# Tokens of two mixture-of-experts layers placed and scattered batch by batch during the attention before them

### What does this kernel compute?

```python
B, S, D = 8, 256, 256                        # 2048 tokens of 256 numbers
x = x + xattn0(layernorm(x), ctx)            # 8 heads of 64
y = layernorm(x)
y = y + msa(layernorm1(y))                   # 16 heads of 16
x = x + y + moe0(layernorm2(y))              # 8 experts, hidden 1024, each token to its best one
x = x + xattn1(layernorm(x), ctx)            # one head of 256
z = layernorm(x)
p = softmax(z @ router_W + router_b)         # 15 experts, hidden 256
top_p, top_i = top_k(p, 3)                   # each token to its best three
x = x + relu(z @ sW1 + sb1) @ sW2 + sb2 + sum_k top_p[k] * expert[top_i[k]](z)
```

### What was edited?

The routing of most tokens moves out of the routing stages into the turns of the attention stage ahead of each. So that a token's slot needs no count of later tokens, the slots are no longer dense: each expert has a region of 2048 rows of its own in DRAM, and the slot is the expert's number times 2048 plus the token's rank. In the first routing 12 of 16 groups of 128 tokens are placed in the last turn with heads, 2 in the turn after it, and 2 remain for the routing stage. In the second, each turn of the cross-attention places one batch (2 groups, 6 scatters), for 6 of the 8 batches, and 4 groups (12 scatters) remain for the routing stage, where half of the shared layer's first products now come after the ranks. The loops of the cross-attention's turns are written out.

The templates now fill all regions, 9 and 16 DMAs in place of 2 and 4, spread in fives over the turns of the first cross-attention. The experts are found with VectorE's instructions for the eight largest of a row and their indices. The routing stage also works out the first row of every tile, and the experts' stage reads these rows from SBUF into registers of SP before each load; a row that is a template gets a place past the outputs by a minimum with a table. The second weights of the first experts are loaded one expert with each batch of the self-attention, where they came as four at its start and four in the routing stage; some of its buffers move to another part of SBUF for that.

```diff
-        m["zs0"] = scratch("zs0", [TILES0 * P, ZW0])
+        m["zs0"] = scratch("zs0", [E0 * B * S + P, ZW0])
...
-        m["zs1"] = scratch("zs1", [TILES1 * P, ZW])
+        m["zs1"] = scratch("zs1", [E1 * B * S + P, ZW])
...
-    def zero_slots(pool):
...
+    fills = [(m["zs0"], ZW0, e) for e in range(E0 + 1)] + [(m["zs1"], ZW, e) for e in range(E1 + 1)]
...
+    def fill_slots(pool, which):
+        for zs, width, e in which:
+            rows, k = (B * S, NT) if (zs.shape[0] - e * B * S) > P else (P, 1)
+            pool.dma_start(zs[e * B * S:e * B * S + rows, :].rearrange("(p t) d -> p t d", t=k),
+                           m["z"][:, 0:k, 0:width]).then_inc(m["zero_fill"], 16)
...
-            if isinstance(b, int) and b == 1:
-                zero_slots(pool)
+            if b > 0:
+                fill_slots(pool, fills[(b - 1) * 5:b * 5])
...
+def own_step(dve, r, *instructions):
+    for ins in instructions:
+        ins.then_inc(r["own"], 1)
+        r["done"] += 1
+    dve.wait_ge(r["own"], r["done"])
...
+def dve_best(dve, r, t0, t1):
+    n, top = t1 - t0, r["top"]
+    src = r["val"][:, 0:n, :] if r["which"] else r["lg"][:, t0:t1, :]
+    own_step(dve, r, *(dve.max(r["best"][:, i, :], src[:, i, :]) for i in range(n)))
+    own_step(dve, r, *(dve.max_index(r["at"][:, i, :], r["best"][:, i, :], src[:, i, :]) for i in range(n)))
+    own_step(dve, r, dve.tensor_copy(r["atf"][:, 0:n, :], r["at"][:, 0:n, 0:top]))
+def dve_choose(dve, r, m, t0, t1):
+    n, E, top = t1 - t0, r["E"], r["top"]
...
+    r["picks"] += 1
+    if r["which"] == 0:
...
+    oh, sel = (v[:, 0:n * top, :].rearrange("p (n k) e -> p n k e", k=top) for v in (r["oh"][r["picks"] % 2], r["sel"]))
+    own_step(dve, r, dve.tensor_tensor(oh, index, atf, ALU.is_equal))
+    own_step(dve, r, dve.tensor_reduce(r["ohb"][:, t0:t1, :], oh.rearrange("p n k e -> p n e k"), AX, ALU.max))
+    dve.nop().then_inc(r["oh_ready"], 1)
+    own_step(dve, r, dve.tensor_tensor(sel, oh, r["best"][:, 0:n, 0:top].unsqueeze(3).to_broadcast([P, n, top, E]), ALU.mult))
+    own_step(dve, r, dve.tensor_reduce(m["cw"][:, t0:t1, 0:E], sel.rearrange("p n k e -> p n e k"), AX, ALU.add))
+    own_step(dve, r, dve.tensor_tensor(sel, oh, r["jx"][:, 0:top].unsqueeze(1).unsqueeze(3).to_broadcast([P, n, top, E]),
+                                       ALU.mult))
+    own_step(dve, r, dve.tensor_reduce(r["dk"][:, 0:n, :], sel.rearrange("p n k e -> p n e k"), AX, ALU.add))
+    own_step(dve, r, dve.scalar_tensor_tensor(m["dest"][:, t0:t1, 0:E], r["dk"][:, 0:n, :], float(B * S),
+                                              m["tokens"][:, t0:t1].unsqueeze(2).to_broadcast([P, n, E]), ALU.mult, ALU.add))
+def dve_pos(dve, r, t0, t1, bank):
+    n, E = t1 - t0, r["E"]
+    r["places"] += 1
+    dve.wait_ge(r["rank_ready"], r["places"])
+    own_step(dve, r, dve.scalar_tensor_tensor(r["pos"][:, 0:n, :], r["jx"][:, 0:E].unsqueeze(1).to_broadcast([P, n, E]),
+                                              float(B * S), bank[:, 0:n * E].rearrange("p (n e) -> p n e", n=n),
+                                              ALU.mult, ALU.add))
+def dve_slots(dve, r, m, t0, t1):
+    n, E, top = t1 - t0, r["E"], r["top"]
+    pos = r["pos"][:, 0:n, :]
+    if r["which"] == 0:
...
+    own_step(dve, r, dve.tensor_reduce(r["slotf"][:, 0:n, :].rearrange("p n k -> p (n k)"), sel, AX, ALU.add))
+    own_step(dve, r, dve.tensor_copy(m["slots"][:, t0:t1, 0:top], r["slotf"][:, 0:n, :]))
+    dve.nop().then_inc(r["slots_ready"], 1)
...
+def pe_ranks(pe, r, m, nth, t0, t1, bank):
+    n, E, ohb = t1 - t0, r["E"], r["ohb"]
+    v = bank[:, 0:n * E].rearrange("p (n e) -> p n e", n=n)
+    pe.wait_ge(r["oh_ready"], nth + 1)
+    ins = pe.matmul(v, m["upper"][:, :], ohb[:, t0:t1, :], start=True, stop=(t1 == 1))
+    for t in range(t1 - 1):
+        lo = max(t + 1 - t0, 0)
+        ins = pe.matmul(v[:, lo:n, :], m["ones"][:, :], ohb[:, t:t + 1, :].to_broadcast([P, n - lo, E]),
+                        start=False, stop=(t == t1 - 2))
+    ins.then_inc(r["rank_ready"], 1)
+def pool_scatter(pool, r, m, nth, pairs):
+    width, zs = (ZW0, ZW)[r["which"]], m[f"zs{r['which']}"]
+    pool.wait_ge(r["slots_ready"], nth + 1)
+    for t, k in pairs:
+        r["scatters"] += 1
+        pool.indirect_dma_start(zs, bass.IndirectOffsetOnAxis(m["slots"][:, t, k:k + 1], 0), m["z"][:, t, 0:width], None)\
+            .then_inc(r["sent"], 16)
...
+            if isinstance(b, int) and b == B - 1 and s == 3:
...
+                pe_ranks(pe, ro, m, 0, *GA, f_ps)
+            if isinstance(b, int) and b == B and s == 5:
+                pe_ranks(pe, ro, m, 1, *GB, f_ps)
...
+            if isinstance(b, int) and b == B - 1 and s == 1:
+                ge(dve, t_dve, 2 * (B - 2))
+                dve_best(dve, ro, *GA)
+            if isinstance(b, int) and b == B - 1 and s == 2:
+                dve_choose(dve, ro, m, *GA)
+            if isinstance(b, int) and b == B - 1 and s == 4:
+                dve_place(dve, ro, m, *GA, f_ps)
+            if isinstance(b, int) and b == B and s == 0:
+                ge(dve, t_dve, 2 * (B - 1))
+                dve_best(dve, ro, *GB)
+                dve_choose(dve, ro, m, *GB)
+            if isinstance(b, int) and b == B and s == 5:
+                dve_place(dve, ro, m, *GB, f_ps)
...
+            if isinstance(b, int) and b == B - 1 and s >= 6:
+                ge(pool, t_pool, 2 * (B - 2))
+                pool_scatter(pool, ro, m, 0, [(s - 6, 0)])
+            if isinstance(b, int) and b == B and s == 3:
+                pool_scatter(pool, ro, m, 0, [(10, 0), (11, 0)])
+            if isinstance(b, int) and b == B and s == 12:
+                ge(pool, t_pool, 2 * (B - 1))
+                pool_scatter(pool, ro, m, 1, [(t, 0) for t in range(*GB)])
...
-            for e in range(E0 // 2):
-                sp.dma_start(w2v[:, e, :], a["w2"][e]).then_inc(m["w2_in"], 16)
...
+            for f in range(B):
+                sp_front(sp, f, f % 2)
+                sp.dma_start(w2v[:, f, :], a["w2"][f]).then_inc(m["w2_in"], 16)
...
+                for b in range(4):
+                    shared_h(pe, b)
+            pe_ranks(pe, r, m, nth, *last, ranks)
+            for t in range(NT):
+                ins = pe.matmul(counts[:, 0:E], m["ones"][:, :], r["ohb"][:, t, :], start=(t == 0), stop=(t == NT - 1))
+            ins.then_inc(r["rank_ready"], 1)
             if which == 1:
-                pe.wait_ge(slots_ready, 1)
+                for b in range(4, B):
+                    shared_h(pe, b)
+                pe.wait_ge(r["slots_ready"], nth + 1)
...
+                dve_shift(dve, r, *last)
+                dve_probs(dve, r, *last)
+            dve_best(dve, r, *last)
+            dve_choose(dve, r, m, *last)
+            dve_place(dve, r, m, *last, ranks)
+            dve.wait_ge(r["rank_ready"], r["places"] + 1)
+            own_step(dve, r, dve.tensor_tensor(cmp, counts[:, 0:E].unsqueeze(2).to_broadcast([P, E, NC]),
+                                               steps.unsqueeze(1).to_broadcast([P, E, NC]), ALU.is_gt))
...
+            own_step(dve, r, dve.tensor_copy(m["owner"][:, 0:tiles], own_f))
...
+            own_step(dve, r, dve.tensor_copy(m["row"][:, 0:tiles], row_f))
             if which == 1:
                 for b in range(B):
...
-            pool.wait_ge(m["zero_fill"], 16 * 6)
...
+            pool_scatter(pool, r, m, nth, [(t, k) for t in range(*last) for k in range(top)])
+            pool.wait_ge(r["sent"], 16 * NT * top)
...
+        dve.tensor_tensor(m["to"][:, j:j + 1], zt[:, u, bass.ds(e + DEST, 1)], m["spill"][:, v:v + 1], ALU.min)\
+           .then_inc(meta_ready, 1)
+    def tile_rows(engine, j, n):
+        return list(nc.values_load_multi_w_load_instructions(m["row"][0:1, bass.ds(j, n)], engines=[engine],
+                                                             min_val=0, max_val=E * NT * P)[1])
+    def load(sp, row, u):
+        sp.dma_start(zt[:, u, :], zs[bass.ds(row, P), :]).then_inc(z_in[u], 16)
...
+            row = tile_rows(mybir.EngineType.SP, 0, U)
             for j in range(U):
-                load(sp, j, j)
+                load(sp, row[j], j)
             if which == 0:
...
+                for j in range(-1, tiles - AHEAD):
+                    sp_step(sp, j, j % U, True)
+            else:
+                for j in range(-1, tiles - AHEAD):
+                    k = j + AHEAD
+                    if k % 4 == 0:
+                        row += tile_rows(mybir.EngineType.SP, k, min(4, tiles - k))
+                    sp_step(sp, j, j % U, True, row[k])
...
+            if 0 <= b - 3 < EARLY:
+                pe_ranks(pe, r, m, b - 3, 2 * (b - 3), 2 * (b - 3) + 2, vl_ps[:, 32:64])
...
+            if 0 <= b - 3 < EARLY:
+                dve_pos(dve, r, 2 * (b - 3), 2 * (b - 3) + 2, vl_ps[:, 32:64])
...
+            if 0 <= b - 2 < EARLY:
+                dve_probs(dve, r, 2 * (b - 2), 2 * (b - 2) + 2)
```

(152 more changed lines are left out.)

126 lines of the change are left out of this document (49 added, 77 removed).

### What did one profiled run look like?

The page is one execution under the profiler, slowest core; times in us unless marked ns, Lnnn a source line. Parts: engine busy times, 40 slices in busy tenths (PEclk is TensorE's granted clock), DMA queues, the critical chain, the costliest instruction groups (busy, mean ns, idle before and its releaser), DMA issues. The chain is left out here.

```text
span 1157.8 us, 23084 instructions
## 1 busy us (share of the span) xinstructions
PE 945.5 (82%) x7896; PEld 799.6 (69%) x7897; DVE 557.4 (48%) x1506; ACT 442.7 (38%) x994; POOL 330.9 (29%) x345
## 2 busy tenths in 40 slices
PE   6999999964889879899509999997997870999990
PEld 4677777752778768888409999986886640788880
DVE  2655555653777877778400000003654710455555
ACT  2544444521776757768101111112333300333330
POOL 2210000001444445546350111110111176244440
PEclk9999999996898978989558999997999895899995
DMA  6091000016222233222259555404430032333438
GB/s 219 33 363 52 8 7 0 1 34 208 83 84 70 61 93 97 70 74 52 86 179 336 184 181 181 136 27 144 146 116 1 21 118 111 116 121 123 129 102 299
DMA packets 76569, 129.26 MB, mean 112 GB/s; under 512 B 10096, under 2 KB 55552, under 8 KB 72256
## 3 DMA queue, kind: packets, MB, share of 16 engines
q1 hardware_dynamic: 63616, 91.05, 24.8%
q0 software_dynamic: 9968, 32.64, 7.7%
q10 hardware_dynamic: 2896, 4.35, 1.1%
HBM read 83.85 MB, written 44.17 MB: 111 GB/s over the span
## 5 line engine op out<-in xcount | busy, mean ns | idle before, releaser
L1360 POOL DMA_INDIRECT ys<-r_all,to x85 | 81.5, 959 | 250.4 <-DVE r_all L1331 159.5
L1290 PE MATMUL bank<-w_all,r_all 128*128 x616 | 146.8, 380 | 0.0
L741 ACT ACTIVATE r_all<-bank,r_all 128x256 f32<-128x256 f32 x256 | 109.0, 483 | 56.3 <-DVE r_all L792 55.5
L1290 PEld LDWEIGHTS bank<-w_all,r_all 128*128 128x128 f32 x616 | 110.6, 190 | 12.0 <-issue 0.4
L639 PE MATMUL bank<-ident,r_all 128*128 128x128 f32 x512 | 91.5, 308 | 2.1 <-issue 1.5
L1297 ACT COPY r_all<-bank 128x256 f32<-128x256 f32 x85 | 31.8, 374 | 159.7 <-PE bank L1236 156.0
L792 DVE TENSOR_REDUCE r_all<-bank 128x2 f32<-128x512 f32 x128 | 86.1, 680 | 13.5 <-PE bank L629 13.3
L1256 PE MATMUL bank<-r_all,w_all 128*128 128x128 f32 x736 | 88.8, 280 | 3.7 <-DMA w_all<-in_w 3.7
L1256 PEld LDWEIGHTS bank<-r_all,w_all 128*128 128x128 f32 x736 | 86.8, 197 | 4.2 <-issue 4.1
L798 POOL TENSOR_TENSOR r_all<-r_all 128x512 f16<-128x512 f32 x64 | 76.1, 1189 | 44.8 <-ACT r_all L748 44.8
L1236 PE MATMUL bank<-ident,r_all 128*128 128x128 f32 x170 | 34.2, 284 | 66.4 <-DMA r_all<-zs 36.1
(11 more groups left out here) (192 smaller groups left out, 1827.0 us busy)
## 6 DMA issues: line engine op xcount, KB each, us to landing
w_all<-in_w SPq DMA_DIRECT2D x31, 1024.0 KB, 5.0
r_all<-zs SPq DMA_DIRECT2D x62, 144.0 KB, 2.1
w_all<-in_ew SPq DMA_DIRECT2D x12, 640.0 KB, 4.9
zs<-z_all POOLq DMA_DIRECT2D x3, 2304.0 KB, 23.0
w_all<-k_parts SPq DMA_DIRECT2D x16, 384.0 KB, 4.3
q_parts<-w_all SPq DMA_DIRECT2D x24, 128.0 KB, 2.3
k_parts<-w_all SPq DMA_DIRECT2D x8, 384.0 KB, 2.6
w_all<-q_parts SPq DMA_DIRECT2D x16, 192.0 KB, 3.5
```

The costliest lines, as they stand in the source:

```text
L741: ins = act.activation(p[:, h % 2, q, :], s_ps[h % 2][:, q * S:(q + 1) * S], ACT.Exp, bias=nmax[:, h % 2, q:q + 1])
L1290: ins = pe.matmul(y_ps[p][:, 0:D], hT[:, p, i, :], w2[:, bass.ds(e * (MK * D) + i * D, D)], start=(i == 0), stop=(i == MK - 1))
L1360: pool.indirect_dma_start(ys, bass.IndirectOffsetOnAxis(m["to"][:, j:j + 1], 0), y[:, u, :], None).then_inc(y_out[u], 16)
```

### How fast was the old version?

| | before |
|---|---|
| median of 3 runs | 1157.9 us (1157.03 to 1161.17) |
| profiled execution: its time, its span | 1159.58 us, 1157.8 us |
| PE busy | 945.5 us, 82% |
| DVE busy | 557.4 us, 48% |
| ACT busy | 442.7 us, 38% |
| POOL busy | 330.9 us, 29% |
| mean granted clock of TensorE | 0.894 of full speed |
| read from, written to HBM | 83.85 MB, 44.17 MB |

### Faster or slower?

Change in run time: -2.7%.

The changed kernel takes 1126.44 us (median of 4, 1126.08 to 1129.69), the kernel before 1158.57 us in the same comparison: a ratio of 0.9733, with a 95% interval of 0.9714 to 0.9752. The profiled execution has a span of 1124.8 us, 33.0 us less than the one before.

A forecast was written before the change was run, and what follows sets the result against it. It took both routings to be bound by the number of GpSimd's scatters, with TensorE idle. Terms of -16 - 36 + 14 + 5 + 1 + 2, about -30 us, gave 1128 us, range 1108 to 1145 us.

The forecast's parts named there:

- The first routing: Between first routing's slots and first tile load: fourteen of 16 scatters leave, about 17.7 us; with row reading, about 16 us saved.
- reading the rows: Reading tile rows into SP's registers: 2 us in the first routing, and 2 us more ahead of the second experts.
- The second routing: Shared layer to first tile load: 12 of 48 scatters remain, ending under that layer, which ends 3 us earlier; 34 us go.
- TensorE's clock at the start of the second experts: After the second routing: another 2 us go because TensorE's granted clock does not fall in a long idle stretch.
- The second cross-attention: Added small VectorE operations and TensorE rank products lengthen its 11.9 us turns by 2 us each, 14 us given back in all.
- The self-attention: Some 30 VectorE operations enter one full turn of the self-attention: 5 us given back.
- The templates: Writes growing from 12 MB to about 53 MB fit before the first cross-attention's end, beside a busy TensorE: 1 us given back.

### Why was the prediction right, and where terms of it were not?

The main cause of the outcome, 1126.4 us after 1158.6: scatters left the two stretches in which nothing but GpSimd's queue was left to wait for. With the placing of the first routing alone put back into its stage the kernel took 1138.9 us, with that of the second alone 1141.2, with both 1154.7, which is a ratio of 0.9978 to the kernel before, with an interval of 0.9962 to 0.9995. So of the 32 us, 28 are the placing ahead of time and 3 to 4 the rest of the change. The forecast was 1128 us.

Term by term, by the traces:

- **The first routing: forecast 16 us off, measured 20.2.** The forecast took away fourteen scatters of 1.27 us and added 2 us for reading the rows of the tiles; both came so. What was missed is that the chain in front of them shortens as well: from the last logits to the first scatter it was 7.9 us for sixteen groups and is 3.5 us for two. From there 4.4 + 17.7 us less some 2 us for the rows of the tiles give the 20.2.
- **The second routing: forecast 34 us off, less 2 for reading the rows, measured 33.1.** Twelve scatters in place of 48 were to end under the shared layer's products, and did. The layer ends 2.9 us sooner after the last logits (3 forecast), and the 33.3 us from its end to the tiles' first load shrink to 3.0.
- **TensorE's clock at the start of the second experts: forecast 2 us from a granted clock that no longer falls in a long idle stretch. This step failed.** The clock still falls: TensorE stands for 5.1 us at the change of stages, and the granted clock is 0.50 of full speed, the lower level of 1.2 GHz, when the first tile comes. From the first load to the first scatter of results it does take 11.3 us in place of 12.5, but it takes 11.5 us in the kernel with both placings put back, where TensorE stands for 36 us ahead of the first tile. The mean granted clock in the first 10 us is 0.67 in the changed kernel, 0.65 with both put back and 0.59 before. So some 0.2 us belong to the shorter idle stretch (0.5 against the 11.8 us with the second placing alone put back). Most of the 1.2 us goes with the arrival of the first tile: the first product comes 2.1 us behind the first load, where it came 2.9 us behind it, and 2.2 with both placings put back. Why it comes sooner was not tested; with the first placing alone put back it took 3.6 us.
- **The second cross-attention: forecast 14 us given back, measured 11.6.** Its turns went from 11.9 to mostly 13.9 us, as forecast. With the 36 scatters held back the turns stayed at 13.2 to 13.8, so the price is VectorE's and TensorE's part. A part shows as clock: the mean granted clock over the stage fell from 0.97 to 0.89, and eight products with 257 columns took 3.29 us in one turn of the changed kernel, at a granted clock of 0.58, and 1.91 at 1.00 with the placing taken out. What came before these products is more waiting of TensorE: 0.80, 0.66 and 0.36 us at three places, where it was 0.53 and 0.16 us at two. The timeline of TensorE in the changed kernel:

```profile
855.72 0.66 PE L1677 MATMUL bank<-ident,w_all 128*128 128x128 f32 x4 [0.80 <-ACT w_all L1740]
857.04 0.19 PE L698 MATMUL bank<-oh_bf,upper 128*128 128x30 bf16 x1 [0.66 <-ACT w_all L1751]
...
858.61 0.99 PE L1677 MATMUL bank<-ident,w_all 128*128 128x128 f32 x4 [0.36 <-DVE w_all L137]
```

  The four transposes take 0.66 us at first and 0.99 us three microseconds later. The Trainium skill, in "TensorE: Matmul & The Clock Gate", section "What's actually happening", says that the clock follows how busy the engine has lately been and knows two levels; the trace agrees, with the same products at 3.29 and 1.91 us. But the turns of the changed kernel tell that most of the 2 us do not come from the clock. Busy times of one turn without placing and of two full ones (PE, PEld, DVE, ACT, POOL, then granted clock, DMA share, GB/s):

```profile
806.90:818.80 11.90, 11.25 (x60) 9.81 (x60) 7.23 (x29) 4.64 (x11) 2.12 (x4) 1.00 0.39 129
845.30:858.70 13.40, 11.58 (x67) 9.90 (x68) 10.99 (x50) 4.55 (x11) 8.16 (x11) 1.00 0.52 182
858.70:872.60 13.90, 13.15 (x69) 11.32 (x70) 11.05 (x50) 4.64 (x11) 8.21 (x11) 0.88 0.17 65
```

  At a full clock the turn is already 1.5 us longer, as TensorE idles 1.8 us of it in place of 0.7; at 0.88 it is another 0.5 us longer, and TensorE, busy for 13.15 us, idles less.
- **The self-attention: forecast 5 us given back, measured 12.7 with the first cross-attention's 1.1 taken off. This is the step that failed by most.** It counted some 30 VectorE operations in the last full turn (there are 43 more by the trace, 3.8 to 4.7 us of VectorE's time) and put GpSimd's scatters there at nothing, without a reason. Over the whole stage GpSimd looks free enough for them (busy for 143 of 331 us before). But these scatters come in the half of the turn that has GpSimd's own work: it was already busy for 8.60 of 11.13 us there, and with the scatters it is busy for 12.70 of 14.97. The turn grew from 23.9 to 34.0 us in the changed kernel's profile, and to 30.4 and 31.7 in those of two kernels with the same code in this stage. With the 14 scatters held back it took 27.2 us, and its second half was as short as before (11.1 us in both). So the part of VectorE and TensorE costs 2.4 to 3.3 us, less than forecast, and the scatters 3 to 4 us there and 1 to 2 in the tail turn (18.1 us without them, 19.4 and 20.5 with). That is some 8 of the 12.7 us. Another 1.5 us lies in earlier turns, and some 3 us of the last full turn stood in the changed kernel's own profile alone; neither is explained.
- **The templates: forecast 1 us, measured 1.1** at the first logits of the self-attention (353.6 against 352.5), with 40.7 MB more written, beside a TensorE that is as busy as before. The six other kernels with these templates have that point at 350.9 to 354.2 us, so a cost of 1 us is not told from none.
- **A gain that the sum did not have:** 3.5 us from the first tile's load to the second cross-attention's first logits. In the kernel with both placings put back it is 2.8 us, so most of it does not belong to the placing. About 0.9 us of it is the way from the first load to the first product, 2.3 us where it was 3.2; the rest is not explained. The last stretch, from the second experts' first load to the end, is 1.6 us shorter (1.3 with both put back), and the 1.2 us above lie in it.

That the forecast's total came so near is in part luck, as misses of both signs met: it gave back 8 us too little for the self-attention, against 4 us too little taken off for the first routing and 1 for the second, 2 too much given back for the cross-attention, and 3.5 us of a gain that was not in it.

How a scatter can slow the turn shows in two timelines. VectorE's smallest operation of the tail's layernorm, 128 x 2 numbers, stands beside GpSimd's work. In the changed kernel:

```profile
553.69 1.93 DVE L131 TENSOR_SCALAR r_all<-r_all 128x2 f32<-128x2 f32 x1
555.53 0.68 DVE L951 TENSOR_REDUCE r_all<-bank 128x2 f32<-128x512 f32 x1
```

```profile
553.28 0.98 POOL L712 DMA_INDIRECT zs<-z_all,slots  x1 [0.16 <-issue]
554.29 1.29 POOL L1085 TENSOR_TENSOR x_all<-x_all,w_all 128x512 f32<-128x512 f32 x1
555.74 0.98 POOL L712 DMA_INDIRECT zs<-z_all,slots  x1 [0.17 <-issue]
556.75 0.74 POOL L149 TENSOR_TENSOR r_all<-r_all,power 128x2 f32<-128x2 f32 x1
```

With the scatters held back:

```profile
547.94 0.69 DVE L131 TENSOR_SCALAR r_all<-r_all 128x2 f32<-128x2 f32 x1
```

```profile
547.33 1.26 POOL L1077 TENSOR_TENSOR x_all<-x_all,w_all 128x512 f32<-128x512 f32 x1
548.71 0.70 POOL L149 TENSOR_TENSOR r_all<-r_all,power 128x2 f32<-128x2 f32 x1
```

A scatter ahead of GpSimd's addition moves it back by about a microsecond. VectorE's operation ends only when GpSimd's addition does, in both kernels (555.62 and 555.58 us; 548.63 and 548.59), so it lasts 1.93 us in place of 0.69, and the maximum behind it, for which the next head waits, comes later by as much. The power comes behind a second scatter, 1.1 us after the variance is there and not 0.1. The Trainium skill, in "SBUF — State Buffer", section "SBUF: two separate sides", says that VectorE in some of its modes and GpSimd hold one pair of ports in turn, each for a whole instruction; these two pairs of ends agree with it. In the changed kernel, though, VectorE's operation began 0.6 us ahead of the addition, beside the scatter, and no run shows what held it until then. Nor is it always this operation: in two other kernels with the same code in this stage it took 0.17 us, though it began beside a scatter as well, and the 128 x 512 operation behind it, which takes 0.68 us elsewhere in the turn, took 2.0. In these two VectorE also stood 1.15 us for the power behind the second scatter. How the 3 to 4 us divide among such delays was not measured.

### What carries over to other kernels?

A queue of scatters that stands alone between two stages is worth its length as far as nothing else runs beside it: with 14 and 36 scatters and the choices ahead of them placed earlier, the two ways to the first tile fell by 20 and 33 us, for some 12 us of longer turns in each attention stage. For the price, look at the part of the turn into which the new work falls, and at each engine in it: an engine that is busy for 43% of a stage, as GpSimd was in the self-attention, can be nearly full in the half of a turn that matters, while the scatters were nearly free in turns in which GpSimd had 2 us of work in 12. Cutting VectorE's block into pieces and spreading them over the turn ahead gained nothing (1129.0 us against 1126.4); whether fewer operations would was not tried.

### What did the runs show that was not expected?

- 36 scatters among the turns of the cross-attention cost 0.9 us up to its last logits and some 3 us behind them, 14 in the self-attention about 5 us.
- Those 3 us are pieces of work at the end of a stage, which hold all engines here: in the changed kernel the last scatters of the cross-attention's own block end at 902.65 us, 4.1 us after its last logits, and TensorE stands 4.42 us until then. With the scatters held back the products of the shared layer begin 1.35 us after the last logits.
- VectorE's instructions for the eight largest numbers of a row and their places took 0.91 us and some 1.7 us for twelve groups of 128 tokens and 8 experts, and the choice for all twelve 2.9 us with the copy; yet with the first placing put back, the way from the last logits of the self-attention to the first scatter took 7.4 us for sixteen groups, hardly less than the 7.9 of the longer chain before.
